# Lo parts from GpSimd to the vector engine, an eviction and a copy moved on ScalarE, and a later place for one segment's expert steps

## The chip, the cores and the metric

One core of a Trainium2 chip runs the whole program. The metric is the device time of one execution in microseconds (us); the median of several runs stands for a kernel. The engines are TensorE (PE; its weight loads are PEld), the vector engine (DVE), ScalarE (ACT), GpSimd (POOL) and SyncE (SP), which issues most transfers.

## What is computed

Three parts follow one another for 128 batch items. A tokenizer: four layer norms with three convolutions between them, then a product. An attention with gates over 205 tokens of 64 features for each item (128 from the tokenizer, 77 given). A mixture of experts: each token is sent to 2 of 16 experts.

```python
h = layernorm(x);  h = relu(conv1(h));  h = layernorm(h)
h = relu(conv2(h)); h = layernorm(h);  h = relu(conv3(h))
h = layernorm(concat(h)) @ out_w + out_b          # 128 tokens of 64
h = concat([h, txt]);  h = h + attention(layernorm(h))
z = layernorm(h);  top2, idx = top_k(z @ gate_w + gate_b, 2)
y = z + sum(softmax(top2) * expert[idx](z))       # expert: relu(z@w1+b1)@w2+b2
out = h + layernorm(y) * gamma + beta
```

## The kernel before

**Turns.** The 128 items are 16 groups of 8 (NG = 16). The program is a list of 22 turns, written out for each engine by hand. In turn t the group t is in the convolutions 1 and 2, group t-1 in convolution 3, group t-2 in the first half of the attention and t-3 in its second half. Each group is also one segment of the experts (13 columns of 128 tokens); its tokens are routed in turn t = group + 4, so the experts of a segment run in the turn behind that. From turn 16 on no new group enters: this is the drain, in which the last groups go through attention and experts.

**Hi and lo parts.** The convolutions run in float16 with two halves of each operand: hi is the rounded value, lo is the rest. After each of the four layer norms (number k = 0 to 3) the vector engine makes the scaled values `full` in two operations (norm_gains, L769 and L770), ScalarE rounds them to hi (high, L1117), and GpSimd subtracts hi from `full` and writes lo (low, L1400), with three instructions for k = 0 and 1 and two for k = 2 and 3, ten a turn, of 128 partitions x 512 elements. A convolution waits for lo (norm_lo_ready). The fourth result, `res`, is turned on TensorE (turn_result, L1523) and copied by ScalarE (turned, L1137) ahead of the product that makes the tokens.

**Experts.** For each segment the vector engine chooses the experts (choose, L893 to L912), TensorE adds up the counts (L1597), and the vector engine assigns rows (assign, L926 to L950; it writes `slot` at L941). GpSimd then scatters the tokens' rows to xs_dram (26 indirect transfers, L1453), SyncE loads them as tiles, TensorE, ScalarE and the vector engine run one expert step after the other (a step: turning tile x, the hidden product of the tile before, the result product of the one before that; L1612, L1617 and L1623; ScalarE's evictions L1255, L1259 and L1264; the bias L957 on the vector engine), SyncE stores results to es_dram, GpSimd gathers them (26 indirect transfers, L1470), and the vector engine closes the chunk (close_first, L965 to L976, close_last, L983 to L986).

**Order.** Each engine works through its own list in order. A turn has 12 places (m0 to m11) for expert steps, spread between the convolutions and products on TensorE, and four gaps (A to D) for transfers on GpSimd, one behind each lo part. The function plan, run when the program is built, gives each step a place and each scatter and gather a gap; open_from is the first place at which the steps of a segment may stand. In the kernel before, a segment's scatter is split over the gaps A, B and C (2, 9 and 2 columns), behind the gather of an earlier chunk in gap A. In the drain, gather 12 stands in gap C of turn 17, scatter 14 in gap D of turn 17 with its first step from place 2 of turn 18, and scatter 15 in gap D of turn 18. The attention of the last group ends on TensorE at place 8 of turn 18, where its tokens are turned (L1582); ScalarE copies them, stores them and loads the logits of segment 15 for the choice.

**PSUM.** All products but the convolutions share three double banks in a ring. So the second half of the sums (L1573) waits until ScalarE has copied the turned result out of its bank, and the hidden product of step m2 waits for the eviction of step m1 and for the combination of the first half.

## Time and profile before

| | before |
|---|---|
| median of 3 runs | 2137.47 us (2134.16 to 2140.08) |
| profiled execution | 2137.29 us |
| its span, first to last instruction | 2135.4 us |
| busy: PE / PEld | 1738.0 / 1023.4 us |
| busy: DVE / ACT / POOL | 1426.3 / 1219.7 / 1117.4 us |
| mean granted clock of TensorE | 0.871 |

Busy is the time in which an engine had an instruction running; matmuls overlap one another, so PE's busy time is not work at full speed. The granted clock is 1 at 2.4 GHz and 0.5 at 1.2 GHz. In a timeline each line is a run of like instructions with its start and length; in brackets stands how long the engine was idle before it, and whose result ended that. Turn 9, from one eviction of the first convolution to the next, lies at 856.1 to 967.4 us.

### The profile page before, as it was taken

The page shows a single profiled execution, that of the slowest core. Times are in us where ns is not written, and L with a number is a line of the kernel's source. Part 1 is how long each engine was busy: PE and PEld are TensorE (multiplying, and loading weights), DVE is VectorE, ACT ScalarE, POOL GpSimd, SP SyncE. Part 2 cuts the span into 40 slices and gives each one's busy share as a digit, 9 for nine tenths or more (in the row PEclk, how much of TensorE's full clock was granted, in tenths as well). Part 3 has the DMA queues.
Part 4 walks back from the last instruction along what each step waited for, and adds up shares of the span by engine and source line. Part 5 has one row for each costly group of instructions (what it writes and reads, how often), then busy time and mean ns, then how long its engine had stood idle before and what let it go on. Part 6 is the DMA issues. An engine that isn't in the chain of part 4 may idle for free. (4 is left out here: it accounts for less than half of the span.)

```text
span 2135.4 us, 33167 instructions
## 1 busy us (share of the span) xinstructions
PE 1738.0 (81%) x9872; PEld 1023.4 (48%) x9872; DVE 1426.3 (67%) x3080; ACT 1219.7 (57%) x2741; POOL 1117.4 (52%) x1036
## 2 busy tenths in 40 slices
PE   4689899899989999999999999989998775835440
PEld 1234444455555555555555555545555454625330
DVE  3343677858687979697978787878877663714124
ACT  2345576667676767575757585857577544423120
POOL 3121111626756666575748474847485755362745
PEclk9899999999999999999999999999997866655555
DMA  4000010334444445454444454535354544634621
GB/s 163 15 18 18 1 46 16 86 94 126 130 121 128 133 115 143 122 139 119 131 126 132 114 142 108 158 96 159 104 143 109 157 134 140 185 107 126 171 73 48
DMA packets 308435, 234.59 MB, mean 110 GB/s; under 512 B 98272, under 2 KB 290656, under 8 KB 308128
## 3 DMA queue, kind: packets, MB, share of 16 engines
q1 hardware_dynamic: 259528, 191.34, 31.8%
q0 software_dynamic: 26624, 26.93, 5.3%
q10 hardware_dynamic: 22104, 14.21, 2.5%
q8 instruction: 79, 1.29, 0.3%
q14 instruction: 100, 0.82, 0.1%
HBM read 169.67 MB, written 62.66 MB: 109 GB/s over the span
## 5 line engine op out<-in xcount | busy, mean ns | idle before, releaser
L1514 PE MATMUL conv_bank<-act,w_hi 128*128 128x512 f16 x2400 | 738.3, 390 | 57.0 <-POOL act L1400 40.3
L1453 POOL DMA_INDIRECT xs_dram<-rows,slot x416 | 488.9, 1175 | 208.7 <-issue 161.6
L1470 POOL DMA_INDIRECT got<-es_dram,slot x390 | 397.6, 1019 | 178.6 <-issue 115.9
L1514 PE MATMUL conv_bank<-act,w_lo 128*128 128x512 f16 x1200 | 465.4, 388 | 0.0
L1514 PEld LDWEIGHTS conv_bank<-act,w_hi 128*128 128x128 f16 x2400 | 235.1, 100 | 356.5 <-issue 91.1
L1400 POOL TENSOR_TENSOR act<-full,act 128x512 f16<-128x512 f32 x128 | 153.9, 1229 | 459.1 <-ACT act L1117 458.6
L1514 PEld LDWEIGHTS conv_bank<-act,w_lo 128*128 128x128 f16 x1200 | 118.9, 99 | 152.4 <-issue 12.7
L1255 ACT ACTIVATE xT<-double 128x256 f32<-128x256 f32 x176 | 66.3, 377 | 214.3 <-PE double L1623 207.4
L1623 PE MATMUL double<-expert,hid 128*128 128x64 f32 x1168 | 170.2, 296 | 0.0
L1623 PEld LDWEIGHTS double<-expert,hid 128*128 128x128 f32 x1168 | 165.6, 219 | 2.3 <-issue 1.1
L1259 ACT ACTIVATE hid<-double,expert 128x128 f32<-128x128 f32 x584 | 165.6, 374 | 0.0
L1612 PE MATMUL double<-xT,expert 64*128 64x128 f32 x1168 | 120.1, 330 | 39.7 <-issue 24.2
L1110 ACT ACTIVATE h<-h,shift,rstd 128x128 f32<-128x128 f32 x256 | 101.8, 481 | 81.6 <-DVE shift L764 81.6
L1130 ACT ACTIVATE x_room<-conv_bank,cb 128x512 f32<-128x512 f32 x48 | 32.8, 683 | 199.6 <-PE conv_bank L1514 199.4
L1617 PE MATMUL double<-ident,x_tile 128*128 128x128 f32 x352 | 89.2, 341 | 65.8 <-DMA x_tile<-xs_dram 65.8
L1612 PEld LDWEIGHTS double<-xT,expert 64*128 64x128 f32 x1168 | 89.8, 215 | 104.7 <-issue 69.2
L1110 ACT ACTIVATE x_room<-x_room,shift,rstd 128x192 f32<-128x192 f32 x256 | 128.8, 599 | 6.7 <-DVE shift L764 6.7
L752 DVE BATCH_NORM_STATS2 stats<-x_room 128x6 f32<-128x192 f32 x256 | 77.2, 376 | 63.2 <-ACT x_room L1130 53.9
L1096 ACT ACTIVATE lnv<-var,eps 128x8 f32<-128x8 f32 x64 | 19.4, 304 | 172.9 <-DVE var L758 172.7
L957 DVE TENSOR_TENSOR o_tile<-o_tile,expert 128x256 f32<-128x256 f32 x146 | 62.0, 425 | 77.3 <-ACT o_tile L1264 77.2
L1400 POOL TENSOR_TENSOR res<-full,res 128x512 f16<-128x512 f32 x32 | 36.5, 1159 | 144.9 <-ACT res L1117 144.9
L769 DVE TENSOR_TENSOR full<-x_room,gam 128x1536 f32<-128x1536 f32 x32 | 64.2, 2005 | 66.1 <-ACT x_room L1110 66.1
(260 smaller groups left out, 3331.8 us busy)
## 6 DMA issues: line engine op xcount, KB each, us to landing
expert<-in_experts SPq DMA_DIRECT2D x560, 128.5 KB
x_tile<-xs_dram SPq DMA_DIRECT2D x176, 128.0 KB
es_dram<-o_tile SPq DMA_DIRECT2D x176, 128.0 KB
x_room<-in_x SPq DMA_DIRECT2D x16, 768.0 KB, 4.7
stream<-tok_dram SPq DMA_DIRECT2D x16, 768.0 KB
tok_dram<-tm SPq DMA_DIRECT2D x13, 576.0 KB
xs_dram<-rows,slot POOLq DMA_INDIRECT x416
got<-es_dram,slot POOLq DMA_INDIRECT x390
```

The costliest lines, as they stand in the source:

```text
L752: last = dve.bn_stats(stats[k][:, b, :], source(k, b))
L769: c.link(dve.tensor_tensor(full_of(k), whole(k), gains(k, gam), ALU.mult))
L1110: last = act.activation(source(k, b), source(k, b), ACT.Identity, bias=shift[:, k, b:b + 1], scale=rstd[k][:, b:b + 1])
L1255: act.activation(xT[:, :], tile[:, 1, 256:512], ACT.Copy).then_inc(turned_tile_copied, 1)
L1259: last = act.activation(hid[hidden % 2][:, n, :], tile[:, n % 2, 128 * (n // 2):128 * (n // 2) + 128], ACT.Relu, bias=experts[WHICH[hidden ...
L1400: last = pool.tensor_tensor(halves(k, 1)[:, w], full_of(k)[:, w], halves(k, 0)[:, w], ALU.subtract)
L1453: pool.indirect_dma_start(xs_dram[s.no % XR], bass.IndirectOffsetOnAxis(ap=slot[0:p, s.no % GR, m, col:col + 1], axis=0), rows[0:p, rows_a ...
L1470: pool.indirect_dma_start(got[BUFFER[c]][0:p, col - first, m, :], None, es_dram[s.no % ER][0:s.slots * QR], bass.IndirectOffsetOnAxis(ap=s ...
L1514: mm = pe.matmul(dst, wt[k][:, o:o + T], src[:, half, w_in, :, kh:kh + J], start=(n == 0), stop=(n == last_n))
L1612: mm = pe.matmul(tile[:, n % 2, at_:at_ + 128], wt[q, n, 0:128], xT[q, at_:at_ + 128], start=True, stop=True)
L1617: mm = pe.transpose(tile[:, 1, 256 + 128 * n:384 + 128 * n], x_tiles[turned_ % XRING][:, 2 * n:2 * n + 2, :].rearrange("p n f -> p (n f)") ...
L1623: mm = pe.matmul(tile[:, 0, 256 + 64 * n:320 + 64 * n], hid[result % 2][:, n, :], experts[WHICH[result]][:, n, 128:192], start=True, stop= ...
```

## The change

All lo parts are made by the vector engine: `low` moves there and takes the places that the diff shows. GpSimd's list holds the transfers alone. The planner puts a whole scatter into gap B, gathers in the drain only in gap A (or behind a scatter as before), and lets the steps of the segment whose scatter ends in gap D of turn 17 (segment 14) begin at place 8 of turn 18 instead of place 2. Worked through, this moves gather 12 from gap C of turn 17 to gap A of turn 18, the first tile of segment 14 from the second step of place 6 to place 8 of turn 18, and that of segment 15 from place 3 to place 5 of turn 19; up to there all steps stay where they were. On the vector engine the shift of norm 3 goes ahead of the masks 2 and 3, and the bias of place 11 ahead of the assignment. On ScalarE the copy of the turned result goes ahead of an exponential, the eviction of place 1 ahead of the eight scalings of norm 2, and the hi part 3 ahead of the eviction of place 11. TensorE waits once more, for the zeroed padding, which GpSimd's own lo parts had followed in its list.

```diff
--- planner
-                scatter_room = (4, 18, 4, 0)[gap] if t < NG else 26
+                scatter_room = (0, 26, 0, 0)[gap] if t < NG else 26
...
-                            open_from[s.no] = t * PLACES + (6 if t < NG + 3 else 12, 12, 12, 14)[gap]
+                            open_from[s.no] = t * PLACES + (6 if t < NG + 3 else 12, 12, 12, 20 if t == NG + 1 else 14)[gap]
...
-                elif t >= NG or gap == 0:
+                elif gap == 0:
                     gather()
                     scatter()
--- vector engine
+            def low(k, i, free, count):
+                dve.wait_ge(norm_hi_ready[k], i + 1)
+                wait(dve, free, count)
+                for w in range(COLS[k]):
+                    last = dve.tensor_tensor(halves(k, 1)[:, w], full_of(k)[:, w], halves(k, 0)[:, w], ALU.subtract)
+                last.then_inc(norm_lo_ready[k], 1)
...
             norm_gains(0, 0, None, 0)
+            low(0, 0, conv_done[1], 0)
...
                 for s in routed_at(t, False):
                     choose(s)
+                if on(t - 1):
+                    low(2, t - 1, conv_done[3], (t - 1) * 2)
...
                 if (t, 1) in CLOSE and t < NG + 2:
                     close_first(CLOSE[t, 1])
+                if on(t):
+                    low(1, t, conv_done[2], t * 2)
                 if on(t - 2):
                     gates(t - 2)
...
                 bias_results(t, 10)
+                if on(t - 1):
+                    norm_shift(3, t - 1)
                 if on(t - 2):
                     mask(t - 2, 2)
                     mask(t - 2, 3)
-                if on(t - 1):
-                    norm_shift(3, t - 1)
+                if on(t + 1):
+                    low(0, t + 1, conv_done[1], t * 3 + 3)
                 if on(t - 2):
                     weigh(t - 2)
                 if on(t - 1):
                     norm_gains(3, t - 1, norm_lo_ready[1], t + 1 if on(t) else NG)
+                bias_results(t, 11)
+                if on(t - 1):
+                    low(3, t - 1, result_turned, t - 1)
                 for s in routed_at(t, True):
                     assign(s)
-                bias_results(t, 11)
--- ScalarE
                 evict(t, 0)
+                if on(t - 2):
+                    turned(t - 2)
                 if on(t - 3):
                     exp_in_place("gexp", exponent_steps_made, (t - 3) * 2 + 2, factor_ready, scale=-1.0)
-                if on(t - 2):
-                    turned(t - 2)
+                evict(t, 1)
                 if on(t - 1):
                     scale_rows(2, t - 1)
-                evict(t, 1)
                 evict(t, 2)
...
+                if on(t - 1):
+                    high(3, t - 1, result_turned, t - 1)
                 evict(t, 11)
                 if on(t - 2):
                     values(t - 2)
-                if on(t - 1):
-                    high(3, t - 1, result_turned, t - 1)
--- GpSimd
-                pool.memset(v[:, :, 2 + J:JP], 0.0)
+                pool.memset(v[:, :, 2 + J:JP], 0.0).then_inc(padding_zeroed, 1)
...
             for t in range(TURNS):
-                if on(t - 1):
-                    low(2, t - 1, conv_done[3], (t - 1) * 2)
-                move_rows(t, 0)
-                if on(t):
-                    low(1, t, conv_done[2], t * 2)
-                move_rows(t, 1)
-                if on(t + 1):
-                    low(0, t + 1, conv_done[1], t * 3 + 3)
-                move_rows(t, 2)
-                if on(t - 1):
-                    low(3, t - 1, result_turned, t - 1)
-                move_rows(t, 3)
+                for gap_ in range(4):
+                    move_rows(t, gap_)
--- TensorE, first item of a convolution
                     pe.wait_ge(conv_weights_lo_made, k)
+                    pe.wait_ge(padding_zeroed, k)
```


## Rows read from the trace of the kernel before

**Rows 1.** Windows: length, busy (count) of PE, PEld, DVE, ACT, POOL, PEclk, DMA, GB/s
```profile
745.80:856.10 110.30, 102.57 (x626) 59.68 (x624) 90.06 (x192) 75.29 (x172) 70.57 (x62) 0.97 0.48 128
856.10:967.40 111.30, 104.63 (x617) 60.29 (x615) 89.91 (x192) 75.24 (x172) 69.96 (x62) 0.94 0.47 127
...
862.20:872.50 10.30, 8.78 (x34) 4.89 (x35) 7.98 (x15) 7.27 (x19) 2.27 (x2) 0.50 0.49 134
```

**Rows 2.** Timeline of PE round a turn boundary: start, us, instruction, idle before and releaser
```profile
842.41 1.65 PE L1538 MATMUL double<-arena,total 128*128 128x410 f32 x4 [2.49 <-DVE arena L828]
...
855.45 1.07 PE L1523 MATMUL double<-ident,res 128*128 128x128 f16 x16 [1.22 <-POOL res L1400]
...
860.42 1.63 PE L1573 MATMUL double<-st,vt 77*64 77x77 f32 x24 [1.34 <-ACT arena L1137]
863.72 1.23 PE L1612 MATMUL double<-xT,expert 64*128 64x128 f32 x8 [1.67 <-issue]
```

**Rows 3.** Timeline of DVE, 759 to 886: small operations, the close, the residual
```profile
759.88 1.25 DVE L896 TENSOR_TENSOR wide<-wide,top 128x208 f32<-128x208 f32 x1
...
763.97 0.38 DVE L896 TENSOR_TENSOR wide<-wide,other 128x208 f32<-128x208 f32 x1
...
786.66 0.17 DVE L755 TENSOR_TENSOR spread<-stats 128x16 f32<-128x16 f32 x1
...
804.11 1.80 DVE L968 TENSOR_TENSOR stream<-stream,got 128x832 f32<-128x832 f32 x1
...
834.03 3.58 DVE L755 TENSOR_TENSOR spread<-stats 128x16 f32<-128x16 f32 x1
...
885.89 1.01 DVE L871 TENSOR_TENSOR arena<-arena 128x820 f32<-128x820 f32 x1 [4.12 <-ACT arena L1172]
```

**Rows 4.** Page, part 5: GpSimd's lo parts
```profile
L1400 POOL TENSOR_TENSOR act<-full,act 128x512 f16<-128x512 f32 x128 | 153.9, 1229 | 459.1 <-ACT act L1117 458.6
...
L1400 POOL TENSOR_TENSOR res<-full,res 128x512 f16<-128x512 f32 x32 | 36.5, 1159 | 144.9 <-ACT res L1117 144.9
```

**Rows 5.** Timeline of POOL in the drain
```profile
1639.87 2.27 POOL L1400 TENSOR_TENSOR act<-full,act 128x512 f16<-128x512 f32 x2 [15.34 <-ACT act L1117]
...
1843.33 1.01 POOL L1470 DMA_INDIRECT got<-es_dram,slot  x1 [41.98 <-DMA es_dram<-o_tile]
...
1879.42 1.01 POOL L1453 DMA_INDIRECT xs_dram<-rows,slot  x1 [0.30 <-issue]
...
1959.27 0.98 POOL L1453 DMA_INDIRECT xs_dram<-rows,slot  x1 [47.18 <-DVE slot L941]
...
2048.05 0.95 POOL L1470 DMA_INDIRECT got<-es_dram,slot  x1 [20.05 <-DVE stream L968]
```

**Rows 6.** Timeline of DVE in the drain
```profile
1678.72 1.89 DVE L965 TENSOR_TENSOR got<-got,gate 128x1664 f32<-128x1664 f32 x1 [10.47 <-DMA got<-es_dram,slot]
...
1849.01 0.17 DVE L941 TENSOR_TENSOR slot<-row_i,high_i 128x13 uint32<-128x13 uint32 x1
...
1939.85 0.38 DVE L893 TENSOR_TENSOR wide<-wide,gate_bias 128x208 f32<-128x208 f32 x1 [5.03 <-DMA wide<-tok_dram]
```

**Rows 7.** Timeline of PE in the drain: first tiles of segment 14
```profile
1915.35 0.69 PE L1617 MATMUL double<-ident,x_tile 128*128 128x128 f32 x2 [33.18 <-DMA x_tile<-xs_dram]
...
1919.40 0.69 PE L1617 MATMUL double<-ident,x_tile 128*128 128x128 f32 x2
```

**Rows 8.** Timeline of DVE in the prologue: a lo part of weights
```profile
10.92 2.21 DVE L738 SCALAR_TENSOR_TENSOR w_lo<-arena,w_hi 128x1920 f16<-128x1920 f32 x1
```

**Rows 9.** Timeline of ACT at the start of turn 9
```profile
858.42 1.86 ACT L1137 ACTIVATE arena<-double 128x2048 f16<-128x2048 f16 x1
860.17 3.17 ACT L1110 ACTIVATE h<-h,shift,rstd 128x128 f32<-128x128 f32 x8
863.25 0.36 ACT L1255 ACTIVATE xT<-double 128x256 f32<-128x256 f32 x1
```

**Rows 10.** Timeline of POOL: the first lo part
```profile
27.37 4.43 POOL L1400 TENSOR_TENSOR act<-full,act 128x512 f16<-128x512 f32 x3 [13.75 <-ACT act L1117]
```

More of the change, by code:

```diff
@@ L343, in build @@
         patterns_made = sem("patterns_made")
+        padding_zeroed = sem("padding_zeroed")
         conv_weights_hi_made = sem("conv_weights_hi_made")
@@ L1393, in _ @@
                 pool.memset(v[:, :, 0:2], 0.0)
-                pool.memset(v[:, :, 2 + J:JP], 0.0)
-            def low(k, i, free, count):
-                pool.wait_ge(norm_hi_ready[k], i + 1)
-                wait(pool, free, count)
-                for w in range(COLS[k]):
-                    last = pool.tensor_tensor(halves(k, 1)[:, w], full_of(k)[:, w], halves(k, 0)[:, w], ALU.subtract)
-                last.then_inc(norm_lo_ready[k], 1)
+                pool.memset(v[:, :, 2 + J:JP], 0.0).then_inc(padding_zeroed, 1)
             pool.iota(e_minus[:, :], pattern=[[1, E]], base=-E, channel_multiplier=0, allow_small_or_imprecise_dtypes=True)
@@ L1438, in _ @@
             pool.wait_ge(patterns_made, PATTERNS)
-            low(0, 0, conv_done[1], 0)
             def scatter(s, lo, hi):
```

## The prediction

> **What bounds the kernel now.** The page first: TensorE is at nine tenths in nearly every slice up to the last quarter, the vector engine at six to nine, GpSimd at five to seven. That is an average over two regimes, so I read the windows next. A steady turn (turns 5 to 15, eleven of them) takes 110.3 or 111.3 us in alternation; in it TensorE is busy 103 to 105, the vector engine 90, ScalarE 75 and GpSimd 70 [rows 1]. The granted clock of such a turn is 0.97 or 0.94: it falls to 1.2 GHz at the turn's start, for 10.3 us in turn 9, and is 2.4 GHz else [rows 1]. From 0.94 and 0.97 the half rate costs 6.7 and 3.3 us a turn, 5 on average.
>
> TensorE's own timeline then shows where it stands still. Around one turn boundary there are four gaps: 2.49 us before the product of the normalizer (waiting for the vector engine), 1.22 us before the turning of the result (waiting for GpSimd's lo part, in every second turn), 1.34 us before the second half of the sums (waiting for ScalarE's copy of the turned result) and 1.67 us before expert step m2 [rows 2]; just then the clock falls. Together 2.49 + 0.6 + 1.34 + 1.67 = 6.1 us of gaps and 5 us of clock: 11.1 us a turn is all that could be won there.
>
> The vector engine's timeline tells why its results are late. The small sum L755 takes 0.17 us in one place and 3.58 us in another; L896 takes 1.25 us and 0.38 us with the same shape [rows 3]. The long ones lie beside a lo part on GpSimd (three instructions of some 1.2 us, [rows 4]). So GpSimd's subtraction stops the vector engine, which is what the product of the normalizer waited for.
>
> The drain is another regime. Segment 14's scatter stands in GpSimd's queue behind the gather of chunk 12, which waits 42 us for stored results, to 1843, and ends before 1879.42, while the scatter's slots were written at 1849 [rows 5, 6]. TensorE runs in order, and a step of segment 14 stands ahead of the last group's token transposes: it blocks 33.18 us [rows 7]. So the last group's choice (1939.85), its scatter (1959.27) and all that follows come late [rows 5, 6].
>
> **The change part by part.**
>
> *Lo parts.* Ten subtractions a turn leave GpSimd (10 x 1.2 = 12 us) and join the vector engine. The form's nearest row there: 128x1920 with float16 out took 2.21 us [rows 8], so 512 elements take 2.21 x 512/1920 = 0.59, I take 0.6 with the overhead shared between instructions back to back: 6.0 us a turn. Bounds: 0.55, and GpSimd's 1.23 [rows 4]. Relief: L755 3.4 us, L896 0.9 and its neighbour of the same shape as much again less 0.1, L968 of the close 0.8 [rows 3], and about 1 in the statistics at the turn's start (an estimate from the same mechanism): 6.8 us. Busy time thus stays where it is; what counts is the place. The 3.4 us stand right ahead of the normalizer, so its product comes 3.4 - 1.8 (lo 1, now earlier in the queue) + 0.8 = 2.4 us sooner against a gap of 2.49: that gap goes. Next late there is the turning of the values, since lo 0 (1.8 us) now stands ahead of the weighting: some 1 us is given back.
>
> *Waits that this adds.* Each lo part waits for its hi part on ScalarE with the vector queue behind it. For 0, 1 and 2 other work lies between (masks, the chunk's close, the choice), and the hi part is done by then. For 3 it is not: gains, hi 3, the eviction of place 11, its bias, lo 3, and behind these the statistics of the next turn. I count 2 to 3 us of idle vector engine, where it idles now too.
>
> *ScalarE's order.* The copy of the turned result (1.86 us, at 858.42) stands now behind an exponential that needs the vector engine, and the eviction of place 1 (863.25) behind eight scalings of 3.17 us [rows 9]. Put ahead, the copy comes some 1 us and the eviction 3 to 5 us sooner. So the gaps of 1.34 and 1.67 become about 1 in all. The price: the scaling starts one eviction later, 1.8 us less the 0.9 and more that the boundary has gained; behind it stand gains 2 and the second half of the combination. I take it as even.
>
> *Sum of a steady turn.* TensorE's side alone would give 2.4 + 0.6 + 2 + most of 5 = 8 to 10 us. But the ring through vector engine and ScalarE (statistics 3, gains 3, lo 3, statistics 2, scaling, gains 2, choice, residual, assignment, gains 1, close, gates, statistics 3) is nearly as long. At the scaling it has gained 1.1 us; the choice gives 1.6 less lo 2's 1.2; the residual waits now 4.12 us for ScalarE's root, which TensorE's lead of several us uncovers [rows 3]; the close gives 0.8, lo 1 takes 1.8. Sum 1.1 + 0.4 + 4.1 + 0.8 - 1.8 = 4.6. I take 4 us, as part of the clock's fall will stay: 11 x 4 = 44 us. Bounds 0 and 8 (0 and 88 us).
>
> *Before the steady turns.* The first lo part took 4.43 us on GpSimd with TensorE waiting [rows 10]; at 0.6 each it is 1.8: 2.6 us. Three more such waits in turns 0 and 1 give about 1.3 each, and turns 2 to 4 some 2 each by the same relief: 2.6 + 4 + 6 = 12 us (bounds 5 and 18).
>
> *Scatters in one place.* All 26 transfers of a segment now follow the gather; GpSimd loses 12 us of lo parts and two waits a turn, and no consumer is placed sooner. Nothing, hidden by 110 - 70 us of room. The extra wait for zeroed padding costs nothing: GpSimd zeroes before it does anything long, and the first product comes at 32 us.
>
> *Drain, turn 16.* Lo 2 with its wait of 15.34 us for ScalarE stands ahead of gather 10, and the vector engine then waits 10.47 us for that gather [rows 5, 6]. Without it the gather starts when the last result is stored, up to 8 us sooner. Against it: the assignment now follows the bias of place 11 and lo 3, +3 us. Gain 5 (bounds -3 and 8).
>
> *Drain, turns 17 to the end.* Gather 12 moves behind scatter 14. The slots come 4 us later (bias 11 first), 1853, so the scatter starts 1879.4 - 1853 = 26 us sooner and its first tile reaches TensorE at 1889 instead of 1915. The token transposes no longer wait for it, but ScalarE's load of the last logits stands behind the two steps of place 8, of 4.05 us each [rows 7]: 1889 + 8 + some 3 for the load (it fits in the vector engine's idle 5.03 before the choice) = 1900 for the choice, against 1939.85 [rows 6]: 40 us. From there to the scatter one more step (4 us) lies in between: 36 us. At the end gather 14 waits 20.05 us for the close of chunk 13, which stands behind place 11 of turn 19 [rows 5]; segment 15 now begins two places later in the turn, so place 11 comes two steps (8 us) sooner after its first tile. Gain 36 + 8 = 44 us; bounds 15 (only the 33 us block shortened by half) and 55.
>
> *Total.* 44 + 12 + 5 + 44 = 105 us. The profiled execution took 2137.29 us (its span 2135.4 and 1.9 around it), the median of the runs 2137.47: 2137.5 - 105 = 2032 us.
>
> **The rivals.**
>
> 1. *Slower: the vector engine becomes the ring that bounds the turn.* From gains 1 to the weighting it has no idle time; if the long instructions are not GpSimd's doing, or return with transfers beside them, the ten subtractions add their 6.0 us to each turn: +66, against 12 + 44 of the ends: 2147. At 0.7 us each it is 2158; I name 2150. It decides from a relief under about 1 us a turn. The 0.17 against 3.58 speaks against it. The Trainium skill (Perfetto Trace Analysis, Identifying the Most-Contended Engine) says to take the engine of highest occupancy as the one to relieve; by that rule the change moves work from the emptier to the fuller engine, 90 against 70 us of the turn, and the time would be this rival's. The trace speaks for the rule in the busy shares and against it in where the idle time lies.
>
> 2. *The steady turns stay.* The boundary's gaps return as waits on lo 3 or on the later scaling, and the clock falls as before: 2137 - 12 - 5 - 44 = 2076. For it: the ring through lo 3 is long.
>
> 3. *The drain gives little.* The tail is paced by what follows (gather 13, 14, 15 one behind the other), or the two steps ahead of the last logits take more: 15 instead of 49, 2066; if the end loses as much as it gains, 2081.
>
> 4. *More:* the clock holds and the turn loses 7 us: 77 + 12 + 50, 1998.
>
> **How the numbers follow.** Chances: forecast 0.58 (2010 to 2055), rival 2 0.15, rival 3 0.12, rival 4 0.09, rival 1 0.06. The range 1996 to 2085 takes in rivals 2 to 4 and the bounds that are not all reached at once. A measurement here can tell about 0.3% (6 us) from no change: faster 0.93, within 0.02, slower 0.05.
>
> **What would show it.** Right: no instruction L755 or L896 beyond 0.5 us; the lo subtraction on the vector engine at 0.55 to 0.65 us; the gap before the normalizer's product under 0.5 us; steady turns of 105 to 108 us with a clock above 0.97; scatter 14 ahead of gather 12, no block of over 10 us before the last token transposes, and the last scatter some 36 us sooner against the turn's beginning. Wrong: steady turns of 110 us or more, a vector engine with 96 us busy in them, a lo subtraction of over 0.9 us, or a new wait of ScalarE's on lo 3's statistics; in the drain, the choice of segment 15 still behind its scatter's steps.

## The result, and the profile after

The changed kernel takes 2005.65 us (median of 4 runs, 2004.84 to 2007.3) against 2138.16 for the kernel before on the same chip (2134.16 to 2140.08, 4 runs): ratio 0.9384, 95% interval 0.9367 to 0.94, so 132.5 us less. The forecast was 2032, in a range of 1996 to 2085. The sign and the places of the gains came out as forecast; one term, the steady turn, was much too small, and another, the drain, somewhat too large.

To see where the time came from I cut both spans at the same instruction, the first eviction of conv 1 in a turn. Up to turn 5's start: 418.1 us before, 404.3 after. Turns 5 to 14: 110.27 and 103.21 us each. From turn 15's start to the end: 614.7 and 569.0. That is 13.8 + 70.6 + 45.7 = 130 us of the span (2135.4 to 2005.5).

The windows of two steady turns after (columns as in [rows 1]), and of the stretch that answers to the half-rate one there:

```profile
709.30:813.20 103.90, 99.82 (x620) 57.69 (x617) 87.49 (x202) 75.33 (x173) 58.63 (x52) 1.00 0.50 136
813.20:917.00 103.80, 99.80 (x620) 57.68 (x617) 87.12 (x202) 75.33 (x172) 59.72 (x52) 1.00 0.50 137
818.00:829.00 11.00, 11.00 (x63) 5.59 (x64) 7.37 (x19) 8.17 (x20) 6.51 (x7) 1.00 0.50 135
```

The granted clock is 2.4 GHz throughout: in turns 5 to 14 no time at all is at 1.2 GHz, where before it was 9.9 us a turn. The vector engine, with ten more instructions, is busy 87 us instead of 90. Idle time of TensorE is 4.0 us of such a turn, where [rows 1] give 7.7 and 6.7. Nearly all of it, from TensorE's timeline of turn 8 and the boundary behind it (start, us, instruction, idle before and releaser):

```profile
757.78 1.65 PE L1538 MATMUL double<-arena,w_proj_i 128*128 128x410 f32 x4 [1.52 <-ACT arena L1189]
760.28 1.65 PE L1538 MATMUL double<-arena,w_proj_k 128*128 128x410 f32 x4 [0.85 <-ACT o_tile L1282]
...
790.13 0.71 PE L1612 MATMUL double<-xT,expert 64*128 64x128 f32 x8 [0.65 <-ACT o_tile L1282]
803.76 0.33 PE L1558 MATMUL double<-ident,arena 128*128 128x128 f32 x1 [0.56 <-DVE arena L825]
816.30 1.63 PE L1573 MATMUL double<-st,vt 77*64 77x77 f32 x24 [0.38 <-ACT arena L1155]
```

The four gaps of [rows 2] are gone or small: none before the normalizer's product, none before the turning of the result, 0.38 in place of 1.34, none before step m2. Instead ScalarE is late in the middle of the turn (1.52 and 0.85, in turns 7 to 14).

The vector engine's timeline (the first three lines answer to [rows 3]) and, from the groups by line and shape, the lo parts where they now are (instructions, busy us, mean ns, idle before):

```profile
827.10 0.38 DVE L905 TENSOR_TENSOR wide<-wide,top 128x208 f32<-128x208 f32 x1
838.33 1.00 DVE L880 TENSOR_TENSOR arena<-arena 128x820 f32<-128x820 f32 x1
898.09 0.17 DVE L756 TENSOR_TENSOR spread<-stats 128x16 f32<-128x16 f32 x1
904.73 1.88 DVE L778 TENSOR_TENSOR act<-full,act 128x512 f16<-128x512 f32 x3
```
```profile
L778 DVE TENSOR_TENSOR act<-full,act 128x512 f16<-128x512 f32 x128 | 81.0, 683 | 16.1 <-ACT act L1135 16.1
L756 DVE TENSOR_TENSOR spread<-stats 128x16 f32<-128x16 f32 x64 | 11.3, 176 | 2.2
```

The small sum takes 0.18 us in the mean of all 64, the routing's comparison 0.38 (1.25 before), the residual no longer waits for ScalarE (4.12 before). A lo part costs 0.68 us by itself, 1.88 for three in a row.

The drain: GpSimd's first transfers of scatter 14, gather 12, scatter 15 and gather 14; the choice of segment 15 on the vector engine; TensorE's first token transpose of the last group and first tile of segment 14 (compare [rows 5], [rows 6] and [rows 7]):

```profile
1761.57 1.02 POOL L1462 DMA_INDIRECT xs_dram<-rows,slot  x1 [53.55 <-DVE slot L950]
...
1797.02 0.98 POOL L1479 DMA_INDIRECT got<-es_dram,slot  x1 [0.30 <-issue]
...
1840.24 1.02 POOL L1462 DMA_INDIRECT xs_dram<-rows,slot  x1 [10.49 <-DVE slot L950]
...
1919.80 0.96 POOL L1479 DMA_INDIRECT got<-es_dram,slot  x1 [9.98 <-DVE stream L977]
```
```profile
1816.70 0.38 DVE L902 TENSOR_TENSOR wide<-wide,gate_bias 128x208 f32<-128x208 f32 x1 [15.80 <-DMA wide<-tok_dram]
```
```profile
1799.81 0.42 PE L1582 MATMUL double<-ident,arena 128*128 128x128 f32 x1
...
1805.44 0.41 PE L1617 MATMUL double<-ident,x_tile 128*128 128x128 f32 x2 [0.36 <-DMA x_tile<-xs_dram]
```

TensorE waits 0.36 us for segment 14's tile instead of 33.18, and it does so behind the last group's logits, not ahead of its token transposes. Counted from turn 15's start (1520.8 before, 1436.4 after), the choice of segment 15 comes after 380.3 us instead of 419.1, the last scatter after 403.8 instead of 438.5, and from there to the end it is 165.2 us instead of 176.2.

### The profile page after: what moved, and what is told of

It reads as the page before. It is cut to its first block and busy times, and to the rows that moved or that the text cites. A ratio compares the mean times of both kernels' runs of the same rounds, so it can differ in the third digit from the quotient of the medians.

```text
span 2005.5 us, 33173 instructions
## 1 busy us (share of the span) xinstructions
PE 1706.3 (85%) x9872; PEld 1006.5 (50%) x9872; DVE 1411.8 (70%) x3240; ACT 1223.4 (61%) x2741; POOL 931.7 (46%) x876
## 5 line engine op out<-in xcount | busy, mean ns | idle before, releaser
L1623 PE MATMUL double<-expert,hid 128*128 128x64 f32 x1168 | 163.2, 288 | 0.6 <-ACT hid L1277 0.5
L1623 PEld LDWEIGHTS double<-expert,hid 128*128 128x128 f32 x1168 | 157.8, 210 | 2.8 <-ACT hid L1277 1.3
L1612 PE MATMUL double<-xT,expert 64*128 64x128 f32 x1168 | 113.8, 317 | 25.6 <-ACT o_tile L1282 7.2
L1612 PEld LDWEIGHTS double<-xT,expert 64*128 64x128 f32 x1168 | 84.5, 203 | 86.8 <-issue 44.2
L1135 ACT ACTIVATE act<-full 128x512 f16<-128x512 f32 x128 | 72.1, 629 | 44.9 <-DVE full L771 43.1
L771 DVE TENSOR_TENSOR full<-full,bet 128x1536 f32<-128x1536 f32 (+1 forms) x64 | 95.5, 1491 | 2.2
```

The lines of the kernel that those rows point to most:

```text
L771: dve.tensor_tensor(full_of(k), full_of(k), gains(k, bet), ALU.add).then_inc(norm_ready[k], 1)
L1135: last = act.activation(halves(k, 0)[:, b], full_of(k)[:, b], ACT.Copy)
L1612: mm = pe.matmul(tile[:, n % 2, at_:at_ + 128], wt[q, n, 0:128], xT[q, at_:at_ + 128], start=True, stop=True)
L1623: mm = pe.matmul(tile[:, 0, 256 + 64 * n:320 + 64 * n], hid[result % 2][:, n, :], experts[WHICH[result]][:, n, 128:192], start=True, stop= ...
```

## The experiments

The table has every kernel that was run, all measured by one cut: us up to turn 5's start; the mean of turns 5 to 14, and of that the time at 1.2 GHz and TensorE's idle time; from turn 15's start to the end; and the last scatter's start in it. These columns are read from the one profiled execution of each kernel; idle time is the sum of the gaps before TensorE's instructions. The time is the median of the runs; the ratio to the kernel before has its 95% interval.

| kernel | time | ratio | to turn 5 | turn | at 1.2 GHz | idle | turn 15 to end | last scatter |
|---|---|---|---|---|---|---|---|---|
| before | 2138.16 | 1 | 418.1 | 110.27 | 9.90 | 6.94 | 614.7 | 438.5 |
| after | 2005.65 | 0.9367-0.94 | 404.3 | 103.21 | 0 | 3.48 | 569.0 | 403.8 |
| lo_on_gpsimd | 2045.86 | 0.9551-0.9591 | 410.0 | 106.51 | 1.71 | 6.05 | 572.2 | 406.0 |
| act_order_undone | 2050.25 | 0.9578-0.9612 | 407.5 | 107.10 | 7.85 | 4.59 | 571.5 | 407.1 |
| evict_behind_scaling | 2046.59 | 0.9551-0.9607 | 405.4 | 107.23 | 8.19 | 4.41 | 566.6 | 402.8 |
| planner_undone | 2046.33 | 0.9561-0.96 | 404.7 | 103.29 | 0 | 3.58 | 606.2 | 429.6 |
| gather_first | 2019.12 | 0.9431-0.9462 | 402.9 | 103.29 | 0 | 3.58 | 581.4 | 416.4 |
| opening_early | 2028.99 | 0.9478-0.9516 | 403.4 | 103.27 | 0 | 3.57 | 592.2 | 413.5 |
| echo_read | 2118.53 | 0.9882-0.9929 | 425.3 | 111.56 | 7.51 | 8.76 | 577.2 | 411.2 |
| echo_write | 2074.14 | 0.9681-0.9742 | 402.5 | 108.15 | 5.12 | 6.97 | 577.7 | 412.1 |
| echo_read_idle | 2111.15 | 0.9863-0.9903 | 416.9 | 111.48 | 10.58 | 7.76 | 573.7 | 408.7 |
| var3_first | 2052.76 | 0.9561-0.9623 | 412.3 | 107.06 | 8.19 | 4.74 | 568.2 | 403.5 |
| best_c | 2006.57 | 0.937-0.9398 | 402.8 | 104.04 | 3.75 | 2.84 | 565.2 | 399.1 |
| close17 | 2001.46 | 0.9342-0.9397 | 402.9 | 103.29 | 0 | 3.58 | 563.8 | 398.7 |

The theory after the comparison has three parts. (a) GpSimd's subtractions slowed the vector engine by reading beside it. (b) ScalarE's old order made two gaps at the turn's boundary, at which the clock fell. (c) In the drain the planner's order stood in the last group's way. The rivals: that one cause, the lo parts, carried the clock's fall too; or that the drain gained from the quicker attention and not from the planner.

**The parts undone one at a time.** First the lo parts, back on GpSimd:

```
-            low(...) on the vector engine, five places
+            low(...) on GpSimd, at the old five places of its loop
-                scatter_room = (0, 26, 0, 0)[gap] if t < NG else 26
+                scatter_room = (4, 18, 4, 0)[gap] if t < NG else 26
```

> The changed kernel with the lo parts back on GpSimd, at their old places and with the old room for scatters beside them; the scalar engine's new order and the drain's planner stay. Both theories see the gaps ahead of the normalizer product and of the turn of res come back (2.5 and 1.2 us a turn, of which after has less than 0.9 and 0). Theory A: TensorE's clock fell in each steady turn because of the two waits for the scalar engine at the turn's boundary (1.34 and 1.67 us, gone with its new order): here the clock stays at full rate, a steady turn takes 105.5 to 107 us, and with some 10 us more before turn 5 and in the drain the time is 2025 to 2050. Theory B: the clock fell because of the waits for the lo parts: here each steady turn has some 10 us at half rate again and takes 109 to 110 us, and the time is 2070 to 2090.

Measured: 2045.86 us, 106.51 us a turn. TensorE's timeline, the vector engine's with GpSimd's, the windows of one turn and of its half-rate stretch, and from the kernel before a window of turn 9 that answers to it:

```profile
821.54 2.52 PE L1540 MATMUL double<-arena,total 128*128 128x410 f32 x4 [2.49 <-DVE arena L829]
```
```profile
813.17 3.58 DVE L756 TENSOR_TENSOR spread<-stats 128x16 f32<-128x16 f32 x1
...
813.53 3.18 POOL L1401 TENSOR_TENSOR act<-full,act 128x512 f16<-128x512 f32 x3
```
```profile
727.00:834.20 107.20, 99.64 (x597) 56.88 (x597) 89.95 (x192) 75.33 (x172) 70.56 (x62) 0.98 0.48 132
...
822.10:825.50 3.40, 3.40 (x14) 1.70 (x12) 2.51 (x7) 3.40 (x9) 0.58 (x1) 0.51 0.62 114
```
```profile
954.40:957.80 3.40, 3.40 (x14) 1.78 (x12) 2.11 (x7) 2.25 (x6) 0.47 (x1) 0.50 0.61 113
```

The sum of 3.58 us and the gap of 2.49 are those of [rows 3] and [rows 2], to the hundredth, and the sum ends with GpSimd's three subtractions (816.75 and 816.71). The clock mostly holds: 1.71 us a turn at 1.2 GHz, in the stretch behind that gap, some 95 us after the turn's start. The kernel before has this fall too: its 9.9 us a turn are 8.2 at the turn's start and 1.7 some 97 us after it, in five of the ten turns. The fall at the turn's start does not come back. Theory A. One thing that both theories expected is missing: the gap of 1.22 us ahead of the turning of the result is in none of the ten turns, and in none of the next run's, so that either part closes it alone.

Then ScalarE's order:

```
-  turned; exponential; eviction 1; scaling 2     ...  hi 3; eviction 11; values
+  exponential; turned; scaling 2; eviction 1     ...  eviction 11; values; hi 3
```

> The changed kernel with the scalar engine's old order (turned copy behind the exponential, eviction 1 behind the scaling, hi 3 behind eviction 11 and the values); the lo parts stay on VectorE. Theory A (clock tied to the boundary waits for the scalar engine): the gaps of 1.3 and 1.7 us ahead of the token product and the hidden product come back, each steady turn has some 10 us at half rate, takes 108 to 110 us, and the time is 2055 to 2075. Theory B (clock tied to the waits for the lo parts): the gaps come back in part, no time at half rate, 104 to 106 us a turn, 2006 to 2030 us.

Measured: 2050.25 us, 107.10 us a turn. TensorE at the boundary, and the windows of the turn and of the half-rate stretch:

```profile
730.45 1.63 PE L1573 MATMUL double<-st,vt 77*64 77x77 f32 x24 [1.40 <-ACT arena L1155]
733.74 1.23 PE L1612 MATMUL double<-xT,expert 64*128 64x128 f32 x8 [1.66 <-issue]
```
```profile
726.10:833.20 107.10, 102.14 (x622) 59.59 (x620) 87.68 (x202) 75.30 (x173) 57.77 (x52) 0.97 0.48 132
...
732.90:739.70 6.80, 5.96 (x27) 3.86 (x28) 5.27 (x12) 4.15 (x15) 5.28 (x6) 0.50 0.52 139
```

The old pair of gaps is back, and 7.85 of the 9.9 us a turn at 1.2 GHz, at the turn's start. So the two falls of the kernel before are separate: ScalarE's old order brings back the one, the lo parts on GpSimd the other. The turn is about 1 us below what I expected, which was the clock's price: of the 3.89 us that this turn is longer, 1.11 are idle time, so 7.85 us at 1.2 GHz cost about 2.8, or 0.35 us each, if the clock is all that the rest holds.

Then the planner:

```
-  scatter_room = (0, 26, 0, 0)      opening place 20 if t == NG + 1 else 14      elif gap == 0:
+  scatter_room = (4, 18, 4, 0)      opening place 14                             elif t >= NG or gap == 0:
```

> The changed kernel with the three lines of the planner as before (scatter room 4, 18, 4, 0; segment 14 opened at place 14 of turn 17; gathers first at every gap of the drain). Theory A, the forecast's: the drain waits for GpSimd's steps, so it gets 35 to 45 us longer (the last scatter starts some 35 us later, counted from turn 15's start), the steady turns stay at 103.8 us: 2038 to 2052. Rival: the drain gained from the lo parts and the attention's quicker end, and the planner's lines gave at most 10 us: 2006 to 2016.

Measured: 2046.33 us, nearly all of the difference in the drain (37.2 us), the turn unchanged. That is theory A by the time; but the last scatter starts 25.8 us later, not 35. TensorE's first tile of segment 14, and GpSimd's gather 12 and last scatter:

```profile
1819.31 0.69 PE L1617 MATMUL double<-ident,x_tile 128*128 128x128 f32 x2 [28.16 <-DMA x_tile<-xs_dram]
```
```profile
1748.65 0.95 POOL L1479 DMA_INDIRECT got<-es_dram,slot  x1 [42.27 <-DMA es_dram<-o_tile]
...
1867.19 0.98 POOL L1462 DMA_INDIRECT xs_dram<-rows,slot  x1 [51.15 <-DVE slot L950]
```

The block of [rows 7] is back (28.16 for 33.18). The three undone parts cost 40.2 + 44.6 + 40.7 = 125.5 us against 132.5 for the whole change: they nearly add up, and 7 us are not taken apart.

**Which of ScalarE's moves.** Only eviction 1 goes back behind the scaling:

```
-  turned; exponential; eviction 1; scaling 2
+  turned; exponential; scaling 2; eviction 1
```

> The changed kernel with one of the scalar engine's three moves undone: eviction 1 stands behind the scaling of stage 2 again; the turned copy ahead of the exponential and hi 3 ahead of eviction 11 stay. With all three undone a steady turn took 107.1 us and had 7.9 us at half rate, a gap of 1.4 us and, 1.6 us of work later, one of 1.66 us. Theory A: the second gap alone brings the fall back: 1.7 us of gap ahead of the hidden product, 3 to 8 us at half rate a turn, 105.5 to 107 us a turn, 2030 to 2050 us. Theory B: it takes both gaps close together: the gap of 1.7 us comes back, no time at half rate, 103.2 to 104.5 us a turn, 2005 to 2022 us.

Measured: 2046.59 us, 107.23 us a turn, 8.19 of it at 1.2 GHz.

```profile
727.40 1.63 PE L1573 MATMUL double<-st,vt 77*64 77x77 f32 x24 [0.38 <-ACT arena L1155]
731.46 1.23 PE L1612 MATMUL double<-xT,expert 64*128 64x128 f32 x8 [2.42 <-issue]
```
```profile
731.20:738.00 6.80, 6.54 (x29) 4.06 (x30) 5.75 (x14) 4.16 (x14) 5.27 (x6) 0.50 0.53 141
```

With the copy early and the eviction late, the one gap is 2.42 us and the clock falls as with both. Theory A, with a gap longer by 0.7 than I expected: it seems that what the copy's move gains is waited for one step later. The eviction ahead of the scaling, one line, is worth 41 of the 44.6 us of ScalarE's part, with the other two moves in place; alone, without them, it was not run.

**Why lo parts on GpSimd cost.** Here the vector engine's lo parts stay, and GpSimd does idle work beside them, whose output nobody reads.

```
+            echo(k, i): wait for hi part i, then COLS[k] times
+                tensor_tensor(echo_out, 512 float32 constants, 512 float16 constants, subtract)
+            called at the five old places; scatter_room = (4, 18, 4, 0)
```

> The changed kernel, whose results come all from VectorE's lo parts, and beside it GpSimd does subtractions of the same size at the places where it made the lo parts before: 512 columns, one float32 and one float16 operand read, float16 written, of constants into a buffer that nobody reads; nothing waits for them but GpSimd's own later transfers, and the room for scatters is the old one. Theory A, contention: GpSimd's reading slows VectorE's small instructions beside it, as the normalization's spread of 0.17 us that took 3.58 before; here such instructions take over 1.5 us again, a steady turn is 1 to 3 us longer than 103.8, and the time is 2015 to 2050. Rival, the lo parts cost only by their own length and place in the chain: VectorE's instructions keep their length, a turn stays within 0.3 us, and the time is 2004 to 2012.

Measured: 2118.53 us, 111.56 us a turn, far more than the lo parts' own move; both theories were too low. Summed over turns 6 to 13, the vector engine's instructions took 7.2 us more a turn than in after, with the same count. But GpSimd's queue also held its gather behind the echo's wait (its first transfer 14.7 us after a turn's start, 6.9 to 8.4 in after). The next run keeps the waits and takes the reading away:

```
-                tensor_tensor(echo_out, ..., ..., subtract)
+                4 x memset(echo_out as 256 float32, 1.0)
```

> As the run with GpSimd's idle subtractions, but for each of them four fills of 256 float32 columns (some 0.31 us each by the fills at the kernel's start), which write and read nothing: about the same time on GpSimd, at the same places. In the run with subtractions a steady turn took 111.6 us against 103.2, and VectorE's instructions together 7.2 us longer a turn. Theory A: what slows VectorE is GpSimd's reading of two operands beside it: here VectorE's instructions keep their lengths within 0.5 us a turn, a steady turn takes 103 to 104.5 us, and the time is 2004 to 2025. Rival: any work of GpSimd in SBUF slows VectorE: VectorE's instructions get 4 to 8 us longer a turn, a turn takes 107 to 112 us, and the time is 2060 to 2120.

Measured: 2074.14 us (2063.48 to 2079.91, the profile being of the fastest), 108.15 us a turn. The vector engine's instructions kept their lengths (0.01 us a turn more than in after); here the small sum's group, 176 ns as in after:

```profile
L757 DVE TENSOR_TENSOR spread<-stats 128x16 f32<-128x16 f32 x64 | 11.3, 176 | 2.2
```

So theory A holds for the instructions, but the time is the rival's (2060 to 2120): 4.9 us a turn that I had not expected. They come through the queue; the room for scatters, which is the old one here too, costs nothing (planner_undone has it, at 103.29). GpSimd's timeline, the vector engine's close, ScalarE's wait and TensorE's gap:

```profile
738.12 2.89 POOL L1422 MEMSET echo_out<- 128x256 f32 x8 [14.12 <-ACT act L1136]
741.61 1.00 POOL L1491 DMA_INDIRECT got<-es_dram,slot  x1 [0.60 <-POOL echo_out L1422]
```
```profile
781.73 1.93 DVE L975 TENSOR_TENSOR got<-got,gate 128x1664 f32<-128x1664 f32 x1 [3.75 <-DMA got<-es_dram,slot]
```
```profile
796.81 0.30 ACT L1115 ACTIVATE lnv<-var,eps 128x8 f32<-128x8 f32 x1 [5.55 <-DVE var L760]
```
```profile
798.98 1.74 PE L1560 MATMUL double<-arena,w_proj_o 128*128 128x410 f32 x2 [3.96 <-ACT o_tile L1283]
```

The gather starts 15.8 us after the turn's start (725.8), behind a wait for hi 2. The close waits 3.75 us for it (in seven of the turns 6 to 13 some 3.6 to 5), the statistics behind the close are late, ScalarE waits 5.55 us for these with an eviction behind, and TensorE stands 3.96 us. With the lo parts on GpSimd the gather was as late (16.4 us after a turn's start in before, 14.4 to 15.3 in lo_on_gpsimd), but the close waited for it in none of these eight turns in before and in one in lo_on_gpsimd and in echo_read: this loss belongs to the run with the fills, not to the kernel before. How much of it is the wait and how much the fills' own length, no run tells. The third run keeps the reading and takes the queueing away:

```
                 move_rows(t, 0)
                 move_rows(t, 1)
+                if on(t): 10 x tensor_tensor(echo_out, ..., ..., subtract), no wait
                 move_rows(t, 2)
```

> The changed kernel with ten idle subtractions of GpSimd in each turn (13.7 us, operands as in the run echo_read), but behind the turn's gather and scatter and with no wait for a hi part, so in the stretch in which GpSimd stands idle (from some 81 to 95 us after the turn's start): no transfer is behind them. In echo_read VectorE's instructions were 7.2 us longer a turn, but the gather stood behind a wait as well, and that alone cost 4.9 us a turn in echo_write, where VectorE's instructions kept their lengths. Theory A: the reading slows VectorE by itself: its instructions get 4 to 8 us longer a turn, the product of the normalizer (0.84 us to spare) is late by 1 to 4 us, and the time is 2020 to 2060. Rival: the lengthened instructions are hidden beside TensorE and echo_read's loss was the queue's alone: the instructions get longer, but a turn stays within 0.5 us, and the time is 2004 to 2014.

Measured: 2111.15 us, 111.48 us a turn, 10.58 at 1.2 GHz. GpSimd, the vector engine beside it, TensorE, and the half-rate window:

```profile
829.06 15.91 POOL L1499 TENSOR_TENSOR echo_out<-w_hi 128x512 f16<-128x512 f32 x10
```
```profile
831.33 1.63 DVE L754 BATCH_NORM_STATS2 stats<-h 128x6 f32<-128x128 f32 x8
833.00 0.51 DVE L757 TENSOR_TENSOR spread<-stats 128x16 f32<-128x16 f32 x1
833.62 1.10 DVE L759 TENSOR_TENSOR gap<-gap 128x8 f32<-128x8 f32 x1
834.84 1.39 DVE L967 TENSOR_TENSOR o_tile<-o_tile,expert 128x256 f32<-128x256 f32 x1
```
```profile
842.72 3.10 PE L1548 MATMUL double<-arena,total 128*128 128x410 f32 x4 [3.84 <-DVE arena L838]
```
```profile
840.90:847.70 6.80, 4.98 (x16) 2.89 (x16) 6.80 (x10) 2.67 (x7) 3.91 (x3) 0.50 0.76 166
```

Theory A, and beyond its numbers: sixteen us of a subtraction that nobody needs, on an engine that is idle, cost 8.3 us a turn. Many instructions with two operands in SBUF, the engines' on-chip memory, grow: a square of 128x8 takes 1.10 us beside the subtraction in 13 of 13 cases, 0.17 in after, and in the kernel before it took 0.95 to 1.12 beside a lo part in 18 of 18. The statistics, with one operand, keep their 1.63 for eight. The normalizer's product is 3.84 us late, the clock falls in that gap, and its matmuls take 3.10 us instead of 1.65. The Trainium skill (SBUF — State Buffer, Who interferes with whom) says just this: a vector instruction with two inputs there contends with a GpSimd instruction that reads it, not with one that only writes. The three runs agree: 7.2 and 6.9 us more a turn with reads, 0.01 with fills. What the idle copies cost is not what the lo parts cost: the changed kernel makes its own beside them, and the lo parts back on GpSimd cost 3.3 us a turn.

**The drain's two lines.** Each undone by itself:

```
-                elif gap == 0:
+                elif t >= NG or gap == 0:
```

> The changed kernel with one of the planner's three lines undone: in the drain the gathers stand first again at the second half's gaps of turns 16 to 18 (the scatter behind them); the room for scatters and the opening of segment 14's tiles stay as changed. All three undone cost 40.7 us. Theory A: the order of gather and scatter is the whole of it: the last scatter starts some 33 us later (a gather's length), and the time is 2036 to 2050. Rival: the later opening of segment 14's tiles, which keeps TensorE from waiting for them ahead of the last attention group, gives half or more of it: 2012 to 2028.

```
-  open_from = ... 20 if t == NG + 1 else 14
+  open_from = ... 14
```

> The changed kernel with another of the planner's three lines undone: segment 14's first tile may be taken from place 14 of turn 17's count again instead of 20 (six places later); the order of gather and scatter in the drain and the room stay as changed. All three lines undone made the stretch from turn 15's start to the end 37.2 us longer, the order of gather and scatter alone 12.4. Theory A: the two add up, the opening is worth the other 25 us, since TensorE, which runs in order, stands at segment 14's first tiles (28 us with all three undone) ahead of the last group's token transposes: 2025 to 2036. Rival: with the scatter ahead of the gather the tiles are there nearly in time, the two lines do the same thing twice and the opening adds little: 2006 to 2016.

Measured: 2019.12 us (drain 12.4 us longer) and 2028.99 (23.2 longer); together 35.6 of the 37.2 of the whole planner. GpSimd's gather 12 and last scatter in gather_first, and in opening_early TensorE's wait for segment 14:

```profile
1746.46 0.95 POOL L1479 DMA_INDIRECT got<-es_dram,slot  x1 [42.07 <-DMA es_dram<-o_tile]
...
1852.11 0.98 POOL L1462 DMA_INDIRECT xs_dram<-rows,slot  x1 [36.76 <-DVE slot L950]
```
```profile
1800.53 0.69 PE L1617 MATMUL double<-ident,x_tile 128*128 128x128 f32 x2 [7.04 <-DMA x_tile<-xs_dram]
```

The order of gather and scatter moves the last scatter (403.8 to 416.4 us after turn 15's start) and nothing behind it. The opening moves the last scatter by 9.7 us and what comes behind it by 13.5 (drain less last scatter: 165.2 and 178.7). So neither line is the whole of it, as the rival had said for the first and theory A for the second.

**Going further.** The gaps left in the turn, aimed at:

```
-  ScalarE: scaling 1; ReLU 3; inverse root 3; eviction 6       VectorE: gains 1; normed 2; bias 6   lo 0; weigh
+  ScalarE: inverse root 3; eviction 6; scaling 1; ReLU 3       VectorE: normed 2; bias 6; gains 1   weigh; lo 0
```

> The changed kernel with its three largest remaining gaps of TensorE in a steady turn aimed at: on the scalar engine the inverse root of the third variance and eviction 6 ahead of the scaling of stage 1 and of the ReLU of conv 3's first half (now behind both; gaps of 1.52 and 0.86 us ahead of the products i and k); on VectorE the second normalization and bias 6 ahead of the gains of stage 1, and the weighting of the values ahead of lo 0 (0.56 us ahead of the transposes of the values). Theory A: the turn is bound by TensorE and its gaps, 99.8 us of work and 4.0 of gaps: the three gaps fall to under 0.5 us together, a turn takes 101 to 101.7 us, and the time is 1980 to 1992. Rival: the vector and the scalar engine carry a chain from turn to turn, and what is put off (gains, hi and lo of stage 1 for conv 2, lo 0 for the next turn's first convolution) ends late instead: a new gap of 1 to 4 us ahead of conv 2 or of conv 1, 103 to 106 us a turn, 2000 to 2045 us.

Measured: 2052.76 us, 107.06 us a turn. The rival's way, at a place that neither had named and beyond the rival's numbers (103 to 106 us a turn, 2000 to 2045): three gaps are gone, and one of 3.38 is new, released by ScalarE's reading of the next products, which now stands behind the scaling; the clock falls at it (8.19 us a turn).

```profile
781.87 1.23 PE L1612 MATMUL double<-xT,expert 64*128 64x128 f32 x8 [3.38 <-ACT arena L1200]
```
```profile
775.96 3.62 ACT L1128 ACTIVATE x_room<-x_room,shift,rstd 128x192 f32<-128x192 f32 x8
...
780.86 0.96 ACT L1200 ACTIVATE arena<-double,acol 128x820 f32<-128x820 f32 x1
```

Then the drain's next link, a close of 8.5 us ahead of the last group's gates:

```
-  if (t, 1) in CLOSE and t < NG + 2: ahead of the gates      (and the planner's bound, NG + 2)
+  if (t, 1) in CLOSE and t < NG + 1: ahead of the gates      (and the planner's bound, NG + 1)
```

> The changed kernel with one bound moved (NG + 2 to NG + 1, in the planner and in the two engines' loops): in turn 17 the second close of a chunk (nine instructions of VectorE, 8.5 us, behind a gather that lands at 1709.5 us) stands at the turn's end, no more ahead of the last attention group's gates. Theory A: the last attention group is the chain that ends the drain: its gates start some 10 us sooner, so do the last choice of experts and the last scatter, and the time is 1992 to 2000. Rival: the last group's chain waits again elsewhere, or GpSimd's gathers that the close frees end late instead: 2003 to 2015.

Measured: 2001.46 us (2001.18 to 2006.09), ratio 0.9342 to 0.9397. The drain is 5.2 us shorter in the profile, between what the two theories gave; the interval overlaps that of after, so it is not shown to be faster. And with it the weighting ahead of lo 0:

```
-  VectorE: masks; lo 0; weigh
+  VectorE: masks; weigh; lo 0
```

> The changed kernel with turn 17's second close at the turn's end (as in close17, 2001.5 us) and, on VectorE, the weighting of the values ahead of lo 0 (0.56 us of TensorE's gap a turn). Theory A: TensorE's gap ahead of the values' transposes is gone and lo 0 is still in time for the next turn's first convolution: 102.6 to 102.9 us a turn, 1993 to 1998 us. Rival: lo 0, now 1.2 us later, is late for the convolution at the turn's boundary, a gap of 0.5 to 1.5 us there brings some half-rate time back, 103.5 to 106 us a turn, 2003 to 2030 us.

Measured: 2006.57 us (2005.31 to 2010.25, the profile being of the slowest). The gap ahead of the values' transposes is gone and idle time falls to 2.84 us a turn, but the turn is longer, 104.04: in four of the ten turns the clock falls at the boundary. TensorE in turns 8 and 9, and the windows of the two stretches behind:

```profile
711.94 1.63 PE L1573 MATMUL double<-st,vt 77*64 77x77 f32 x24 [0.78 <-ACT arena L1155]
...
815.90 2.35 PE L1573 MATMUL double<-st,vt 77*64 77x77 f32 x24 [0.78 <-ACT arena L1155]
```
```profile
712.90:719.70 6.80, 6.80 (x53) 3.79 (x52) 3.47 (x7) 5.79 (x19) 3.12 (x4) 1.00 0.40 107
...
816.50:826.70 10.20, 10.20 (x53) 5.32 (x46) 6.57 (x17) 9.29 (x25) 5.24 (x5) 0.50 0.42 119
```

The same gap of 0.78 us (0.38 in after) is followed by full rate in one turn and by 10.2 us at half rate in the next. The rival's numbers (103.5 to 106 us a turn, 2003 to 2030), but not its place: the first convolution does not wait, the gap that grew is the one ahead of the second half of the sums. None of the three versions beats the changed kernel by more than a measurement tells.

## Why the prediction was right, and where it was not

*The views and what bounds.* Right: gaps and clock at the boundary, small vector instructions stretched by GpSimd's subtraction, and the block in the drain were each removed by the part that I had tied to them, and came back when that part was undone, but for the 1.22 us ahead of the turning of the result. My reading of turn 9's clock left out a second fall, 98.3 us after the turn's start, for 3.4 us, behind the gap of the normalizer. The time lies below the 2010 to 2055 to which I had given 0.58.

*Lo parts.* 0.6 us forecast, 0.68 measured, just beyond the 0.55 to 0.65 that I had named, 0.63 for one of three in a row. The relief was forecast at 6.8 us (its terms add up to 6.9); by summed instruction times it is 8.4 (the ten lo parts add 6.8, and the sum still falls by 1.6). The gap of the normalizer went, and what I named as next late, the turning of the values behind lo 0, is there with 0.56 us (1 forecast). The idle time that I counted around lo 3, 2 to 3 us, is 2.52 before bias 11 and 3.29 before gains 2, hidden as assumed. That the gather no longer waits behind lo 2 I had not counted, and it is worth little: the close waited for it in none of turns 6 to 13 before.

*The steady turn: the term that was mis-sized.* I wrote 4 us a turn, "as part of the clock's fall will stay", below a ring through the vector engine and ScalarE worked out at 4.6. Measured: 7.06. The ring did not hold the turn at 4.6: the residual's 4.12 us were uncovered as worked out, and of the 8 to 10 us of TensorE's side 7.06 came. On the vector engine, where I had counted 0.8 us of busy time (6.8 less 6.0) and some 4 of waits, busy time fell by 2.3 us a turn (88.1 to 85.8 in the mean of turns 5 to 14) and idle time by 4.7: it is above all the relief that I had put too low. TensorE's idle time fell by 3.46 us and the clock's fall went entirely; the other 3.6 us I put down to it. My full price of that fall, 5 us, was itself too high: by the same working a microsecond at 1.2 GHz cost 0.28 to 0.43 us in the nine kernels of the table that have any. This is what rival 4 described for the turn, to which I had given 0.09. Over turns 5 to 14 that is 70.6 us against 40, and it is more than the whole miss of 26: the drain, put 7 us too high, hides some of it.

*ScalarE's order.* 1.34 and 1.67 us became 0.38 and nothing (about 1 forecast), and the later scaling cost nothing, as I took it. But I had not said on which of the four gaps the clock's fall hung. 8.2 of its 9.9 us a turn belonged to the pair at the boundary, and of that pair to eviction 1.

*Before the steady turns.* 12 forecast, 13.8 measured; the first convolution starts at 29.12 instead of 31.95 us, 2.8 for 2.6.

*Scatters in one place.* Nothing forecast; 103.29 against 103.21 us a turn with the old room: nothing.

*The drain.* From turn 15's start I had 49 and turn 15's own 4, in all 53; measured 45.7. Turns 15 and 16 gave no less than I had put on them: the copy of the last group's turned result (L1137 at 1737.73 before, L1155 at 1641.13 after) comes 12.3 us sooner, where I had 9. With these 9 I had the choice 49 us sooner, and it is 38.8. The step that was too good is TensorE's coming to segment 14's first tile: 369.0 us after turn 15's start, where my working gives 359 (1889 less 1520.8 and 9). It stands there right behind the last group's own transposes (from 363.4) and logits and waits 0.36 us, so that neither the attention nor the tile was there sooner. From the tile to the choice it is 11.3 us (11 forecast), to the scatter 23.5 instead of 19.4 (4.1 more, 4 forecast), and from there to the end 11.0 less (8). Of the 36 us my working put 26 down to the order of gather and scatter; undone alone, it moves the last scatter by 12.6 us, the opening by 9.7, and all three lines together by 25.8.

*The rivals.* The vector engine is not the bound (87 us busy of 103.9, rival 1). The boundary's gaps did not return (rival 2), and the drain gave 45.7 us from turn 15's start, not the 15 of rival 3. The Trainium skill's rule that I weighed there (Perfetto Trace Analysis, Identifying the Most-Contended Engine), to relieve the engine of highest occupancy first, pointed the wrong way as I had applied it, as a warning against work on the fuller of two engines: the vector engine took the work and was busy 87 us a turn instead of 90.

## What to carry to other kernels

A light engine's work is not free because the engine is idle: ask what it reads beside whom, and what stands behind its waits in its own queue; idle copies of the work, one that reads, one that only writes and one without the wait, tell the two apart. Where TensorE's clock falls in every turn, find the gap at which it falls: moving one eviction of some 1.5 us ahead of a scaling gave as much as moving 160 instructions to another engine. And when a kernel stands this close, a gap won at one place is not the gain: of three attempts on what was left, two ended in a fall of the clock that took back more than the closed gaps had won.

## What the runs showed of the hardware

Beside GpSimd's subtraction a vector instruction of 0.17 us with two operands in SBUF took 0.51, 1.10 and 3.58 us in the lines above; beside GpSimd's fills it kept 0.17 to 0.18. The clock's fall is not told by a gap's length alone: in after, 1.52 and 0.85 us of gaps with 1.65 us of work between are followed by full rate in each of the eight turns that have them; in best_c a gap of 0.78 us is followed by 10.2 us at half rate in some turns and by none in others. Why, these runs do not settle. At half rate the normalizer's product took 1.9 times as long (1.65 to 3.10 us) and the hidden product 1.7 times (0.71 to 1.23). Why a microsecond at 1.2 GHz cost no more than 0.28 to 0.43 us of a turn, these runs do not settle either; in two of the stretches shown TensorE was idle for part of it (5.96 us busy of 6.80, and 4.98).
